# Attention and a mixture of experts on one core: the last stage's sums on TensorE, its loads issued together, the residual added within the MoE, and the first layer norm's scaling on ScalarE

**Profiler page.** The page is one execution under the profiler, slowest core; times in us unless marked ns, Lnnn a source line. Parts: engine busy times, 40 slices in busy tenths (PEclk is TensorE's granted clock), DMA queues, the critical chain, the costliest instruction groups (busy, mean ns, idle before and its releaser), DMA issues. The chain is left out here.

```text
span 1248.4 us, 24536 instructions
## 1 busy us (share of the span) xinstructions
PE 1007.9 (81%) x7645; PEld 494.2 (40%) x7645; DVE 1008.7 (81%) x2267; ACT 870.8 (70%) x1049; POOL 608.8 (49%) x795
## 2 busy tenths in 40 slices
PE   3488989989899898988998989887369999999700
PEld 1132222222222222322222222222169999999700
DVE  2588899999999999999999999891646676776476
ACT  1047777777677777776777777678169999998535
POOL 1123233454444444544355445233347777777677
PEclk9999999999999999999999999999679999999955
DMA  2841342332423423234234232210122222224385
GB/s 67 266 137 52 98 133 61 104 98 92 137 60 111 139 68 112 71 118 137 60 104 127 81 118 67 88 37 27 37 71 71 70 68 69 70 69 119 113 241 163
DMA packets 146422, 122.70 MB, mean 98 GB/s; under 512 B 20584, under 2 KB 123794, under 8 KB 146336
## 3 DMA queue, kind: packets, MB, share of 16 engines
q1 hardware_dynamic: 129440, 100.49, 28.7%
q0 software_dynamic: 8448, 16.93, 3.9%
q10 hardware_dynamic: 8448, 4.20, 1.2%
HBM read 68.65 MB, written 52.63 MB: 97 GB/s over the span
## 5 line engine op out<-in xcount | busy, mean ns | idle before, releaser
L844 DVE TENSOR_REDUCE row_max<-score_ps 128x2 f32<-128x1024 f32 x512 | 614.3, 1218 | 51.1 <-PE score_ps L593 46.4
L677 ACT ACTIVATE probs<-score_ps 128x1024 f32<-128x1024 f32 x512 | 519.4, 1024 | 182.1 <-PE score_ps L577 174.3
L555 PE MATMUL av_ps<-probs,v_one 128*9 128x512 f32 x2048 | 268.9, 597 | 9.1 <-ACT probs L677 9.1
L577 PE MATMUL score_ps<-q_stack,k_stack 64*128 64x512 bf16 x1024 | 199.3, 387 | 58.2 <-DVE row_max L844 53.6
L593 PE MATMUL score_ps<-k_stack,q_stack 64*128 64x512 bf16 x1024 | 200.2, 388 | 46.8 <-ACT probs L677 20.0
L1107 ACT ACTIVATE w_cur<-experts 128x1156 f32 x136 | 158.2, 1165 | 42.3 <-PEq L413 21.1
L577 PEld LDWEIGHTS score_ps<-q_stack,k_stack 64*128 64x128 bf16 x1024 | 48.6, 92 | 342.4 <-DVE row_max L844 198.0
L1168 POOL DMA_INDIRECT y_d<-y_out,place x136 | 137.1, 1008 | 43.2 <-POOL y_out L1163 35.0
L914 POOL DMA_INDIRECT routed_d<-rows,slot_i x128 | 124.7, 974 | 47.9 <-issue 38.6
L1072 PE MATMUL up_ps<-xt_sb,w_cur 128*128 128x128 f32 x1088 | 145.8, 278 | 0.0
L1080 PE MATMUL down_ps<-w_cur,hidden_r 128*128 128x128 f32 x1088 | 143.4, 275 | 0.0
(11 more groups left out here) (188 smaller groups left out, 1136.0 us busy)
## 6 DMA issues: line engine op xcount, KB each, us to landing
k_stack<-k_stack_d SPq DMA_DIRECT2D x64, 256.0 KB, 5.3
q_stack<-q_stack_d SPq DMA_DIRECT2D x64, 256.0 KB, 6.3
x_rows_sb<-routed_d SPq DMA_DIRECT2D x136, 65.0 KB, 1.8
y_in<-y_d SPq DMA_DIRECT2D x32, 256.0 KB, 4.1
q_stack_d<-q_parts SPq DMA_DIRECT2D x32, 192.0 KB, 2.9
k_stack_d<-k_parts SPq DMA_DIRECT2D x32, 192.0 KB, 2.8
x_in<-L_attn_x SPq DMA_DIRECT2D x16, 256.0 KB, 6.5
q_stack_d<-q_parts SPq DMA_DIRECT2D x32, 128.0 KB, 2.6
```

Source lines behind the costliest of these rows:

```text
L555: last = nc.tensor.matmul(av_ps[32 * g:32 * g + V_COLS, :], v_one[n.parity][:, kb, HG * hg + g, :], probs[:, (2 * j + g // 2) % P_RING, g ...
L577: last = nc.tensor.matmul(score_ps[2 * s % 3][:, a, :], k_stack[b.parity][at, c, kb * P:(kb + 1) * P], q_stack[b.parity][at, c, :], start= ...
L677: nc.scalar.activation(probs[:, s % P_RING, :, :], score_ps[2 * s % 3][:, :, :], ACT.Exp).then_inc(S["exp_done"], 1)
L844: nc.vector.tensor_reduce(row_max[:, s // (STEPS // 2), :, s % (STEPS // 2)], score_ps[(2 * s + 1) % 3 if cur else s % 2][:, :, :], AX.X, ...
```

**Timings so far.**

- time, median of 3 runs: 1252.39 us (1251.8 to 1253.37)
- profiled execution: time, span: 1250.19 us, 1248.4 us
- TensorE busy: 1007.9 us (81%)
- VectorE busy: 1008.7 us (81%)
- ScalarE busy: 870.8 us (70%)
- GpSimd busy: 608.8 us (49%)
- row maxima on VectorE, 512 of 1218 ns: 614.3 us
- exponentials on ScalarE, 512 of 1024 ns: 519.4 us
- loads of `y_in`; stores of `out`: 32 of 256 KB; 16 of 256 KB

**Computes.**

```python
x = _layernorm(x + attention(x))          # x: (16, 512, 128), 16 heads, rank-8 scores and values
x = _layernorm(x + ffn(x))                # 8 experts, hidden 512, top 2 of each token

# ffn, for each token
gate_probs = jax.nn.softmax(xf @ gate_w.T, axis=-1)
topk_scores, topk_idx = jax.lax.top_k(gate_probs, 2)
topk_scores = topk_scores / jnp.sum(topk_scores, axis=-1, keepdims=True)
h = jax.nn.relu(jnp.einsum('td,ehd->teh', xf, w1) + b1)
expert_out = jnp.einsum('teh,edh->ted', h, w2) + b2
out = jnp.einsum('ted,te->td', expert_out, combine)
```

**Patch.** In attention, VectorE computes only a shift, minus mean times inverse deviation, of four numbers per partition, and ScalarE does the four scalings as activations with scale and bias, one step later each. The store of `x1_d` and its load are gone. In the MoE, GpSimd multiplies the loaded row by 0.5, and VectorE computes weight times result plus that half in one operation, so that the two results of a token together hold the residual. The scatter puts the two results of a token in neighbouring rows of `y_d`. The last stage is in the same block as the MoE, with no barrier: when all scatters have landed, SyncE and ScalarE issue 8 loads each of 512 KB, with 4 KB in one piece, into 16 buffers. TensorE adds the two results by two matmuls with the identity into the MoE's PSUM buffers, VectorE and ScalarE read the sum from there, and SyncE issues the stores. There are eight output buffers in place of four.

```diff
-                    nc.gpsimd.iota(place_i[:, :, :], pattern=[[B * T, 2], [P, QT]], base=0, channel_multiplier=1).then_inc(place_ready, 1)
+                    nc.gpsimd.iota(place_i[:, :, :], pattern=[[1, 2], [2 * P, QT]], base=0, channel_multiplier=2).then_inc(place_ready, 1)
...
+                        def scale_out(n, t):
+                            if t == 0:
+                                act.wait_ge(S["shift_ready"], n.count(1, 1))
+                                wait(act, scattered[n.parity], n.count_parity(8 * 16, 0))
+                            nc.scalar.activation(rows[n.parity][0][:, t, 0:D], res[:, t, :], ACT.Identity, bias=shift[:, t:t + 1],
+                                                 scale=rstd[:, t:t + 1]).then_inc(S["x1_ready"], 1)
...
+                            if SCALE_AT < s <= SCALE_AT + QT and prev:
+                                scale_out(p1, s - SCALE_AT - 1)
...
-                        def scale_out(n, t):
-                            if t == 0:
-                                dve.wait_ge(S["rstd_ready"], n.count(1, 1))
-                                wait(dve, x1_stored[n.parity], n.count_parity(16, 0))
-                                wait(dve, scattered[n.parity], n.count_parity(8 * 16, 0))
-                            nc.vector.tensor_scalar(rows[n.parity][0][:, t, 0:D], res[:, t, :], mean_var[:, t, 0:1], rstd[:, t:t + 1],
-                                                    ALU.subtract, ALU.mult).then_inc(S["x1_ready"], 1)
+                        def shift_out(n):
+                            dve.wait_ge(S["rstd_ready"], n.count(1, 1))
+                            wait(dve, S["x1_ready"], n.count(QT, 0))
+                            nc.vector.scalar_tensor_tensor(shift[:, :], mean_var[:, :, 0], -1.0, rstd[:, :],
+                                                           ALU.mult, ALU.mult).then_inc(S["shift_ready"], 1)
...
-                            if SCALE_AT <= s < SCALE_AT + QT and prev:
-                                scale_out(p1, s - SCALE_AT)
+                            if s == SCALE_AT and prev:
+                                shift_out(p1)
...
-                            sp.wait_ge(S["x1_ready"], p1.count(QT, QT))
-                            sp.dma_start(tokens(x1_d, p1), rows[p1.parity][0][:, :, 0:D]).then_inc(x1_stored[p1.parity], 16)
...
+            y_in = [msb(f"y_in{n}", [P, QT, 2, D]) for n in range(B)]
...
+            sum_ps = [ps[:, :].rearrange("p (t d) -> p t d", d=D) for ps in up_ps]
...
+            def load_y(engine, b):
+                engine.dma_start(y_in[b][:, :, :, :].rearrange("p t w d -> p (t w d)"),
+                                 y_d[b * 2 * T:(b + 1) * 2 * T, :].rearrange("(p n) d -> p (n d)", p=P)).then_inc(f_loaded[b], 16)
...
-                        wait(sp, M["xt_out"], i * RING + (u - 7))
+                        wait(sp, M["half_done"], i * RING + (u - 7))
                         sp.dma_start(x_rows_sb[u][:, :], routed_d[bass.ds(row, P), :]).then_inc(rows_loaded[u], 16)
-                        if isinstance(i, int) and i:
-                            per_tile = B // RING
-                            for b in range(u * per_tile, (u + 1) * per_tile):
-                                sp.dma_start(x1_sb[:, b, :, :], x1_d[b * T:(b + 1) * T, :].rearrange("(t p) d -> p t d", p=P)).then_inc(x1_back, 16)
...
+                    for b in range(0, B, 2):
+                        load_y(sp, b)
+                    for b in range(B):
+                        sp.wait_ge(F["out"], (b + 1) * QT)
+                        sp.dma_start(out_rows[b * T:(b + 1) * T, :].rearrange("(p n) d -> p (n d)", p=P),
+                                     f_out[b % OUTS][:, :, :].rearrange("p t d -> p (t d)")).then_inc(f_stored[b % OUTS], 16)
...
+                    for b in range(B):
+                        pe.wait_ge(f_loaded[b], 16)
+                        if b >= 4:
+                            pe.wait_ge(F["out"], (b - 3) * QT)
+                            pe.wait_ge(F["stats"], (b - 3) * QT)
+                        for w in range(2):
+                            last = nc.tensor.matmul(sum_ps[b % 4], ident[:, :], y_in[b][:, :, w, :], start=(w == 0), stop=(w == 1))
+                        last.then_inc(F["sum"], 1)
...
+                    for n in range(RING):
+                        act.wait_ge(y_scattered[n], 16 * (TILES // RING))
+                    for b in range(1, B, 2):
+                        load_y(act, b)
+                    for b in range(B):
+                        act.wait_ge(F["shift"], b + 1)
+                        if b >= OUTS:
+                            act.wait_ge(f_stored[b % OUTS], 16 * (b // OUTS))
+                        for t in range(QT):
+                            nc.scalar.activation(f_out[b % OUTS][:, t, :], sum_ps[b % 4][:, t, :], ACT.Identity, bias=f_shift[b % 2][:, t:t + 1],
+                                                 scale=f_rstd[b % 2][:, t:t + 1]).then_inc(F["out"], 1)
...
+                        dve.wait_ge(M["y_bias_done"], i * RING + (u + 1))
+                        dve.wait_ge(M["half_done"], i * RING + (u + 1))
+                        nc.vector.scalar_tensor_tensor(y_out[u][:, :], y_bias[u % 2][:, :], weight[u][:, :], half_x[u % 4][:, :],
+                                                       ALU.mult, ALU.add).then_inc(M["y_done"], 1)
...
+                    def shift_of(b):
+                        dve.wait_ge(F["rstd"], b + 1)
+                        if b >= 2:
+                            dve.wait_ge(F["out"], (b - 1) * QT)
+                        nc.vector.scalar_tensor_tensor(f_shift[b % 2][:, :], f_mv[b % 2][:, :, 0], -1.0, f_rstd[b % 2][:, :],
+                                                       ALU.mult, ALU.mult).then_inc(F["shift"], 1)
+
+                    for b in range(B):
+                        dve.wait_ge(F["sum"], b + 1)
+                        if b >= 2:
+                            dve.wait_ge(F["mv"], (b - 1) * QT)
+                            dve.wait_ge(F["shift"], b - 1)
+                        for t in range(QT):
+                            nc.vector.bn_stats(f_stats[b % 2][:, t, :], sum_ps[b % 4][:, t, :]).then_inc(F["stats"], 1)
+                        if b:
+                            shift_of(b - 1)
+                        dve.wait_ge(F["stats"], (b + 1) * QT)
+                        for t in range(QT):
+                            nc.vector.bn_aggr(f_mv[b % 2][:, t, :], f_stats[b % 2][:, t, :]).then_inc(F["mv"], 1)
+                    shift_of(B - 1)
...
-                    def weigh(i, u):
-                        pool.wait_ge(M["y_bias_done"], i * RING + (u + 1))
-                        wait(pool, y_scattered[u], i * 16)
-                        wait(pool, M["y_done"], i * RING + u)
-                        nc.gpsimd.tensor_tensor(y_out[u][:, :], y_bias[u % 2][:, :], weight[u][:, :].to_broadcast([P, D]),
-                                                ALU.mult).then_inc(M["y_done"], 1)
+                    def halve(i, u, done):
+                        pool.wait_ge(M["xt_out"], i * RING + (u + 1))
+                        wait(pool, M["y_done"], done)
+                        nc.gpsimd.tensor_tensor(half_x[u % 4][:, :], x_rows_sb[u][:, 0:D], halves[:, :].to_broadcast([P, D]),
+                                                ALU.mult).then_inc(M["half_done"], 1)
```

More of the change, by code:

```diff
@@ L81, in build_layer @@
     k_stack_d = [nc.dram_tensor(f"k_stack_d{n}", (2, POS, R, PAIRS, T), bf16, kind="Internal").ap() for n in range(2)]
-    x1_d = nc.dram_tensor("x1_d", (B * T, D), fp32, kind="Internal").ap()
     routed_d = nc.dram_tensor("routed_d", (E * CAP + P, ROW), fp32, kind="Internal").ap()
@@ L99, in build_layer @@
         neg_half = sb("neg_half", [P, QT])
+        halves = sb("halves", [P, 1])
         wq_t = sb("wq_t", [P, P])
@@ L155, in build_layer @@
             rstd = asb("rstd", [P, QT])
+            shift = asb("shift", [P, QT])
             rows = [[asb(f"rows{n}_{w}", [P, QT, ROW]) for w in range(2)] for n in range(2)]
@@ L280, in _ @@
                     nc.gpsimd.memset(neg_half[:, :], -0.5).then_inc(const_ready, 1)
+                    nc.gpsimd.memset(halves[:, :], 0.5).then_inc(const_ready, 1)
                     nc.gpsimd.memset(zeros[:, :], 0.0).then_inc(const_ready, 1)
@@ L373, in build_layer @@
                      "red_done negmax_sb yn_inv yn_sb v_sb res_ready stats_ready mv_ready x1_ready "
-                     "qpart_ready kpart_ready maxpart_ready vareps_ready split_done maxsplit_done xbo_ready rstd_ready "
+                     "qpart_ready kpart_ready maxpart_ready vareps_ready shift_ready split_done maxsplit_done xbo_ready rstd_ready "
                      "parts_stored")
@@ L378, in build_layer @@
             stack_loaded = [sem(f"stack_loaded{n}") for n in range(HG)]
-            x1_stored = [sem(f"x1_stored{n}") for n in range(2)]
             scattered = [sem(f"scattered{n}") for n in range(2)]
@@ L794, in route @@
```

(110 more changed lines are left out.)

**Outcome.** The kernel now needs 2.5% less time.

| | before | changed |
|---|---|---|
| time, median | 1252.88 us (8 runs, 1249.41 to 1256.91) | 1221.29 us (8 runs, 1218.73 to 1224.24) |
| ratio | | 0.9747, 95% interval 0.9729 to 0.9766 |
| span of the profiled execution | 1248.4 us | 1217.0 us |

What follows compares the result with a forecast made beforehand. Bounds: VectorE in attention, TensorE in the MoE, a transfer floor and a tail in the last stage. Gains of 12 + 2 + 16 = 30 us gave 1222 us, 8 times in 10 between 1207 and 1238.

Steps and rivals of the forecast that it cites:

- attention: Attention, bound by VectorE: taking four scalings off it was to gain 0.8 us per batch, 12 us over 16 batches.
- MoE: MoE, bound by TensorE for 140 us: one more VectorE operation, 0.3 us in each of 136 tiles, just fits; pace kept.
- last stage: Last stage, 3.28 us per batch from two GpSimd sums, 52 us for 16: sums move to TensorE, 16 us less.
- hand-over: End of the MoE: GpSimd only scatters and the barrier is gone, 2 us less.
- later exponentials on ScalarE: Attention: four activations join steps with an exponential, delaying exponentials the next scores wait on; part of 2.0 us returns.
- the 0.2 to 1.2 us of the estimate: Attention: estimated time of the small shift put on VectorE in place of four scalings, 2.0 us per batch.
- The feared limit by VectorE: MoE, in the slower case of 1267 us: VectorE's added operation and wait become the limit, adding 10 us; slower 0.05.
- that floor and a tail: Last stage: new bound is the transfers' floor, 12.6 MB in 43 us at 291 GB/s, plus a tail.
- TensorE's 1.8 us per batch: Last stage: TensorE's sums, 16 passes' worth of 128 columns per batch at the MoE's 0.111 us.
- half clock: Last stage: TensorE's sums take twice 1.8 us at clock 0.5; if throughout, 3.6 us per batch, 5 us over before.

**Why the prediction was right, and where its reasons were not.**

The prediction was 1222 us for a measured 1221.29, with 30 us of gain for 31.6. The main cause of the outcome is the last stage, which fell from 62.84 to 43.59 us, and in it the sum that left GpSimd: with the sum alone put back there, the stage took 55.75 us and the kernel 1230.76 us. That the total came within 2 us is in part luck: attention was put 3 us too high, the hand-over 1 us and the last stage 3 us too low.

- Attention, predicted 12 us from 0.8 us per batch: 0.8 us per batch was right (50.07 to 49.28 us between batches; with the scaling alone put back on VectorE it was 50.07 again and the kernel took 1231.18 us). The stretch gained 9.0 us, not 12: the first distance is the same in both kernels (48.45 us), the last is 1.0 us longer in the changed one, and others are up to 3 us longer here and there in any kernel. The reason given for the loss between 2.0 and 0.8 us, later exponentials on ScalarE, was not what the trace shows. The 2.0 us are one scaling of 1.17 and three of 0.34 us; the first was replaced by a shift that takes 1.13 us (within the 0.2 to 1.2 us of the estimate), though it has four numbers per partition and takes 0.16 us elsewhere, and the others cost the reductions behind them only 0.25 us each. Together that is the 0.8 us, with nothing left for the exponentials.
- The MoE, predicted to keep its pace with one more operation on VectorE: right, 263.13 us for 263.35, with VectorE's busy time at 120 us of 140 where it was 98. The feared limit by VectorE did not come.
- The hand-over, predicted at 2 us: 3.0 us, from the last matmul to the first load. GpSimd's last scatter is issued 2.5 us after that matmul where it was 3.9, and the load follows 2.2 us later where it was 3.8. The multiplication taken off GpSimd and the missing barrier were not tried apart.
- The last stage, predicted 16 us less: 19.3 us. The direction and its cause, the sum's move off an engine at 3.28 us per batch, held. The step that failed is the new bound, "that floor and a tail", with a floor of 43 us at 291 GB/s. That the stage took 43.6 us is a coincidence. The new loads move 395 to 419 GB/s, and the last lands 20 us before the kernel ends. The pace is 1.85 us per batch, set by a ring (a closed chain of waits) of moments on VectorE, addition and power on GpSimd and shift on VectorE: with one more addition of 0.28 us in it, the pace became 2.13 us and the stage 4.4 us longer. TensorE's 1.8 us per batch was about right (1.7 at full clock) and lies just below the ring. Its half clock came as foreseen, for the first sums only, and is part of why the first shift came 11.6 us after the first load's issue where it was 9.8.
- The gain beside the sum, 7.1 us of the 19.3, was not tried alone. In the trace some 5 us of it are the residual's addition on VectorE, which lengthened GpSimd's own by 0.36 us per batch (3.28 us with it, 2.92 without it and with the sum on GpSimd).
- Sixteen outstanding loads are not a cause: with four, each waiting only for the sum four batches earlier, the stage took 43.64 us. Pieces of 512 bytes, in 32 loads of 256 KB, made it 56.28 us, at 290 GB/s; nearly all of that is one wait for ScalarE, held by its issues until 23 us after the first. Whether the larger pieces are needed when ScalarE issues no loads was not tried. In the kernel of before, with such pieces and all loads on SyncE, the sums waited for a load only in the first two batches, at 3.28 us per batch.

**What to carry to other kernels.**

When a stage gets a shorter ring, find the next limit by listing the ring of waits, instruction by instruction, before taking a rate of transfer from another stage: a sum over engines and bytes gave the right time here for a wrong reason. Work taken off one engine counts at the delay that it gives to the next critical instruction (0.25 us) and not at its length (0.34 us) or its mean with one stalled case in it (0.51 us). An engine that both issues many transfers and computes should issue few, large ones, and a load should not stand behind a store that waits for results: these two cost 12.7 and 9.3 us of a 44 us stage.

**What was unexpected in the hardware.**

- A VectorE operation of two SBUF inputs of 128x4 takes 0.16 us beside an idle GpSimd, 1.13 us in attention beside a GpSimd conversion of 1.29 us that started 0.17 us earlier, and 1.22 us beside a sum of 1.26 us that started 0.06 us earlier. It works the other way too: a GpSimd addition of 128x4 took 0.56 us instead of 0.20 behind VectorE's residual addition.
- On one core the same 8.4 MB moved at 290 GB/s in 512-byte pieces and at 395 to 419 GB/s in 4 KB pieces.
- The issue of one load took ScalarE 0.51 us (median) with 8 loads in its queue and 1.72 us with 16 in 512-byte pieces, while the DMA engines were busy throughout.
